# The layout of an intermediate in a compressed interaction network: field first or batch first

**Trace summary.** The page is one execution under the profiler, slowest core; times in us unless marked ns, Lnnn a source line. Parts: engine busy times, 40 slices in busy tenths (PEclk is TensorE's granted clock), DMA queues, the critical chain, the costliest instruction groups (busy, mean ns, idle before and its releaser), DMA issues.

```text
span 1164.0 us, 17363 instructions
## 1 busy us (share of the span) xinstructions
PE 1118.4 (96%) x4502; PEld 792.7 (68%) x4502; DVE 861.2 (74%) x1470; ACT 907.4 (78%) x3207; POOL 683.0 (59%) x612
## 2 busy tenths in 40 slices
PE   1879899999999999999999999999999999999999
PEld 0656667676767767677667867677667876767656
DVE  3568878788886578888786677889797568878740
ACT  1566788898986689798887679888888578889951
POOL 7888887576774447668584355847575332323330
PEclk9989999999999999999999999999999999999989
DMA  7654332333344432323334532322342622211020
GB/s 229 182 121 122 94 85 75 84 75 86 92 120 111 105 91 75 84 75 91 85 100 109 136 85 74 84 75 75 84 119 76 165 77 78 73 54 49 1 108 1
DMA packets 53495, 107.80 MB, mean 93 GB/s; under 512 B 11505, under 2 KB 25201, under 8 KB 52498
## 3 DMA queue, kind: packets, MB, share of 16 engines
q1 hardware_dynamic: 36994, 87.71, 28.1%
q10 hardware_dynamic: 8208, 16.86, 5.0%
q0 software_dynamic: 8192, 2.11, 2.0%
HBM read 102.44 MB, written 4.20 MB: 92 GB/s over the span
## 4 chain that ended last, share of the span: by engine, by line
PE 83%; ACT 6%; issue 1%; DVE 0%; ACTq 0%; DVEq 0%
PE acc L732 17%; PE y_act_ps L821 13%; PE y_act_ps L825 13%; PE y_act_ps L823 13%; ACT batch_sb L517 5%; PE small_ps L793 5%; PE g_ps L778 5%; PE y_dve_ps L825 4%; PE y_dve_ps L821 4%; PE y_dve_ps L823 4%; PE small_ps L772 1%; PE y_act_ps L849 1%; PE y_dve_ps L849 0%; PE acc L878 0%; PE y_dve_ps L878 0%
## 5 line engine op out<-in xcount | busy, mean ns | idle before, releaser
L517 ACT ACTIVATE batch_sb<-y_act_ps,x0t_sb 128x128 f32<-128x128 f32 x3072 | 823.4, 444 | 173.5 <-PE y_act_ps L825 167.4
L405 POOL TENSOR_TENSOR acc<-acc 128x768 f32<-128x768 f32 (+2 forms) x192 | 243.4, 1268 | 354.0 <-DVE acc L704 343.9
L678 DVE SCALAR_TENSOR_TENSOR batch_sb<-y_dve_ps,x0t_sb,batch_sb 128x128 f32<-128x128 f32 x1024 | 286.9, 341 | 206.6 <-PE y_dve_ps L825 202.5
L391 POOL DMA_INDIRECT xg<-in_table,rows_chunk x256 | 339.0, 1324 | 71.3 <-issue 64.0
L821 PE MATMUL y_act_ps<-w1h,x1h 128*128 128x512 f32 x768 | 360.3, 469 | 13.0 <-DVE x1l L607 5.6
L825 PE MATMUL y_act_ps<-w1h,x1l 128*128 128x512 f32 x768 | 303.0, 395 | 0.0
L823 PE MATMUL y_act_ps<-w1l,x1h 128*128 128x512 f32 x768 | 301.9, 393 | 0.0
L732 PE MATMUL acc<-z,w_sb 128*128 128x512 f32 x510 | 241.6, 593 | 0.0
L704 DVE TENSOR_TENSOR acc<-acc,batch_sb 128x1536 f32<-128x1536 f32 x128 | 225.5, 1762 | 8.0 <-DVE batch_sb L678 0.6
L821 PEld LDWEIGHTS y_act_ps<-w1h,x1h 128*128 128x128 f32 x768 | 145.1, 189 | 87.5 <-issue 26.6
L624 DVE TENSOR_TENSOR z<-xi,xs 128x1024 f32<-128x1024 f32 (+1 forms) x135 | 177.1, 1311 | 9.9 <-issue 7.5
(11 more groups left out here) (71 smaller groups left out, 551.3 us busy)
## 6 DMA issues: line engine op xcount, KB each, us to landing
xs<-x_scratch SPq DMA_DIRECT2D x256, 256.0 KB, 3.8
w_sb<-in_w ACTq DMA_DIRECT2D x52, 256.0 KB, 3.9
g_sb<-in_w SPq DMA_DIRECT2D x2, 2048.0 KB, 11.2
xg<-in_table,rows_chunk POOLq DMA_INDIRECT x256, 3.5
x_scratch<-xg SPq DMA_DIRECT2D x64, 64.0 KB
xi<-x_scratch SPq DMA_DIRECT2D x30, 128.0 KB, 2.7
xs<-x_scratch SPq DMA_DIRECT2D x30, 128.0 KB
batch_sb<-in_w ACTq DMA_DIRECT2D x3, 1024.0 KB, 7.1
```

Source lines behind the costliest of these rows:

```text
L391: nc.gpsimd.indirect_dma_start(out=xg[:, s, j * DIM:(j + 1) * DIM], out_offset=None, in_=table, in_offset=bass.IndirectOffsetOnAxis(ap=row ...
L405: nc.gpsimd.tensor_tensor(acc[:, par, 0:width, :], acc[:, par, 0:width, :], acc[:, par, width:2 * width, :], ALU.add).then_inc(folded, 1)
L517: last = nc.scalar.activation(batch_sb[:, b, i, n * H:(n + 1) * H], y_act_ps[i][:, n * H:(n + 1) * H], ACT.Copy, scale=scale_of(par, q, f))
L678: last = nc.vector.scalar_tensor_tensor(out=slot, in0=y_dve_ps[j % 2][:, n * H:(n + 1) * H], scalar=scale_of(par, q, f), in1=slot, op0=ALU ...
```

**Old kernel.**

| | before |
|---|---|
| time, median of 3 runs (lowest to highest) | 1159.79 us (1151.23 to 1160.3) |
| the profiled execution: time / span | 1165.92 / 1164.0 us |
| busy: PE, ACT, DVE, POOL | 96%, 78%, 74%, 59% |
| mean granted TensorE clock | 0.991 |

**Task.**

```python
for W, b in params:                       # W: (128, 64*64), (128, 128*64), (128, 128*64)
    z = jnp.einsum('bhd,bfd->bhfd', x_vec, input)
    z = z.reshape(B, h * f, d)
    x_vec = jnp.einsum('oc,bcd->bod', W, z) + b[None, :, None]
    outs.append(x_vec.sum(axis=2))
...
h = jnp.concatenate([concat(outs), dense_ctx], axis=1)
h = jnp.maximum(h @ W_top1 + b_top1, 0.0)
h = jnp.maximum(h @ W_top2 + b_top2, 0.0)
y = h @ W_top3
```

**Change tried.**

`g_sb` is laid out [partition, row of the batch, field] in place of [partition, field, row of the batch]. PSUM holds a G result row first, then field, so ACT's copy of 512 elements now writes them in a row (before: neighbours 512 B apart in SBUF). The last layer's matmul for field f reads its 128 rows with a step of 64 floats, 256 B (before: in a row). The view under which the buffer holds the raw weights keeps its layout.

```diff
-        g_sb = sb("g_sb", [P, FIELDS, GB])
+        g_sb = sb("g_sb", [P, GB, FIELDS])
...
-        w1_raw = g_sb
+        w1_raw = g_sb[:].rearrange("p b f -> p (b f)").rearrange("p (f o) -> p f o", o=H)
...
-                nc.scalar.activation(g_sb[:, :, b:b + GPQ].rearrange("p f b -> p b f"),
-                                     bank[:].rearrange("p (b f) -> p b f", f=FIELDS),
-                                     ACT.Copy).then_inc(g_ready, 1)
+                nc.scalar.activation(g_sb[:, b:b + GPQ, :], bank[:].rearrange("p (b f) -> p b f", f=FIELDS), ACT.Copy)\
+                    .then_inc(g_ready, 1)
...
-                    mm = nc.tensor.matmul(x3_ps, w, g_sb[:, f, :],
+                    mm = nc.tensor.matmul(x3_ps, w, g_sb[:, :, f],
                                           start=(f == 0), stop=(f == FIELDS - 1))
```

**Effect.** The kernel now needs 4.6% more time.

| | before | after |
|---|---|---|
| median of 5 runs (lowest to highest) | 1153.77 us (1151.23 to 1160.3) | 1207.27 us (1206.8 to 1220.15) |
| ratio to before, 95% interval | | 1.0462 [1.0422, 1.0503] |
| profiled execution: time / span | 1165.92 / 1164.0 us | 1220.15 / 1218.2 us |
| mean granted TensorE clock | 0.991 | 0.992 |

The kernel became 53.5 us slower. The profiled executions are 12 and 13 us longer than the medians, at nearly the same granted clock, so the two profiles can be set side by side: their spans differ by 54.2 us. Beside the experiments the kernel before was run 13 times (median 1154.68 us); one of these, at 1170.5 us, ran in a slower state and is left out of the ratios, and without it the median is 1154.05 us.

The account below looks back on a forecast made before the run. The prediction took TensorE to bound the kernel. From a start of 1160 us it added 43 us for stepped reads and took off 3 us for shorter copies: 1200 us, range 1150 to 1222.

Parts of the forecast that it names:

- What bounds the kernel: Whole kernel: TensorE is the path, with 83% of the chain of waits, ACT 6%; TensorE busy 20.00 of 20 us at last-layer matmuls.
- What the contiguous copies are worth: ACT's 64 copies into G: each about 450 ns shorter, 29 us of ACT, of which 3 us counted on the path.
- What the stepped read costs: Last layer's 512 matmul records: 195 ns each instead of 112, adding 43 us, all of it reaching the end.
- The step behind it: Last-layer matmul reads: TensorE gets separated elements no faster than ACT's stepped write, 1.53 ns each.
- the fixed 269 ns: ACT's copies: fixed time beside 0.82 ns per contiguous element, from 1024 elements in 1110 ns and 512 in 689 ns.
- The way to the other side: Last-layer matmuls: 32-bit reads' slack absorbs the step, records stay 112 ns, kernel 1156 us; within 1% had chance 0.38.
- The sum: Whole kernel: 1160 us start plus 43 us for reads minus 3 us for copies gives 1200 us.

Follow-up runs that it names:

- run 13: No label but a count: the unchanged kernel before was run 13 times beside the experiments, median 1154.68 us.

**Why the prediction was right, and which terms were off.**

**The main cause.** The kernel is 53.5 us slower (1153.77 to 1207.27 us) because each of the 512 last-layer matmul records, which now read their 128 columns 256 B apart, takes 219 ns instead of 112. That makes 512 x 107 ns = 54.8 us, in an engine that has no idle time to give. It is shown by a kernel that kept the old layout and ACT's slow copies and only made the reads stepped: 1208.76 us against 1154.68 us before, with the tail's 128 records at 28.09 us as in the changed kernel (14.30 us before). Over the whole kernel these records hold 56 us of the chain of waits before and 112 us after.

**What bounds the kernel.** The prediction took TensorE as the path, by its 83% of the chain of waits and 20.00 busy us of 20 where the last layer's matmuls run. Right: the extra time of the records alone accounts for the extra time of the kernel. ACT's idle time before its scaling of y rose from 173.5 to 229.1 us, mostly waiting for TensorE; with the stepped read alone, and ACT's copies as slow as before, it was 197.5 us. ACT's scaling of y holds only 5.5% of the chain before and 6.2% after, most of it in the last chunk, which has no last-layer matmuls between its units.

**What the contiguous copies are worth.** The forecast was 3 us of the 29 us freed. The copies did get shorter, 1143 to 644 ns and 31.8 us in all. With that half of the change alone (contiguous copies and contiguous reads) the kernel took 1156.87 us, ratio 1.0012 [0.9981, 1.0043]: no gain that can be told from none, and ACT's idle time ahead of y grew by 12.3 us, to 185.8 us. The reason read from the trace before (TensorE waits only 0.6 us for these copies) was right. The interval allows a gain of 2.2 us at most, and the few executions at a full granted clock point to 1.8 us, so 3 us is, if anything, too much.

**What the stepped read costs.** This is the term that was mis-sized: 43 us forecast, 54.8 us measured. The forecast borrowed the spacing of ACT's stepped write, 1.53 ns an element, for TensorE's read. TensorE took 219 / 128 = 1.71 ns a column, twice its contiguous 0.87. The step behind it, that a separated element takes TensorE a fixed time as it does ACT, doesn't hold: a read of the split products' type (fp32r), 64 B apart, took 0.43 us for 512 columns instead of 0.23, that is 0.84 ns a column, also about twice its own. In these two types the price goes with the type's own rate, not with a time that another engine shows. So it is in part luck that 1.53 came as near to 1.71 as it did. The 1.53 was itself loosely read: the fixed 269 ns under it comes from two groups of which one reads SBUF and the other PSUM, and a contiguous copy into G turned out at 597 ns in the tail, not 689.

**The way to the other side.** The strongest objection was that plain 32-bit asks for a column only every 0.87 ns, half the rate of the split products, and that this slack could absorb separated elements; the time would have been 1156 us. It doesn't: the 32-bit read slows to 1.71 ns a column. Yet separate fp32r columns come every 0.84 ns, about the pace of the contiguous 32-bit read. Why the 32-bit read doesn't reach that pace with separate columns is open; the objection also took it that TensorE reads each column once in a record, which no run here shows.

**The sum.** 1200 us forecast, 1207.27 measured, inside the range of 1150 to 1222. That range held the 1156 us of the other side too, and slower by over 1% had a chance of 0.55 only, so the time alone would say little for the prediction; what bears it out is the path and the split of the change into its two halves. The two sizes missed by 12 us (read) and up to 3 us (copies), both toward too fast a kernel; the start was taken as 1160 us, where five runs gave a median of 1153.77, which hid 6 us of that. With the measured terms the sum is 1153.8 + 54.8 = 1208.6 us, and the 1.3 us left is within the runs' scatter.

**What to carry to other kernels.**

When a layout makes one engine step and lets another run in a row, give the step to the engine that waits: here 31.8 us freed on ACT were worth about 2 us at most, while the step cost TensorE 54.8 us. Price the moving operand of a 32-bit matmul by how often its columns, in the order in which they are read, pass to another 16 B piece: about twice the contiguous time where every column does, nothing where two neighbouring columns share each piece. A step of two elements was free, and a step of four cost in full. Measure it on the engine that will do the reading, not on another one's step.

**What the runs showed of the hardware that was not expected.**

- The step size matters only through the 16 B pieces, as far as these steps show. With the last layer's plain 32-bit reads at steps of 8, 12, 16, 32 and 256 B a record of 128 columns took 113, 172, 227, 234 and 219 ns; contiguous 112. From 16 B on, more distance costs nothing worth speaking of. The Trainium skill, "SBUF — State Buffer", section "Door 1: The DMA port swizzle", in its note on cachelines, says one can stride for free as far as 4 fp32. Here a step of 4 fp32 cost 227 ns and a step of 2 cost 113, so the measurement decides: free as long as each piece gives at least two neighbouring columns.
- Two types pay in proportion and not in nanoseconds: separate pieces took plain 32-bit from 0.87 to 1.71 ns a column, and fp32r from 0.45 (0.23 us for 512) to 0.84.
- The order "four elements 512 B apart, then 4 B further" cost plain 32-bit in full (223 ns a record of 128 columns) and fp32r little (0.27 us instead of 0.23 for 512). Something makes this order cheap for fp32r, perhaps that it uses a piece again after four columns; what it is, and whether it is the type or the longer read, stays open.
- The modelled length of the slow records (394 ns) overstates what they cost. The distance from one to the next, 28.09 us / 128 = 219 ns, is the number that adds up to the kernel's time.
